# Clearing PSUM banks on TensorE instead of ScalarE in a graph kernel's count stage

### What is the reference?

```python
def gcn_conv(x, src, dst, W, b):          # one of the ten graph products, all over the same edges
    ...
    msgs = h[s] * norm[:, None]
    return segment_sum(msgs, d, num_segments=n) + b
x = layernorm(x + gcn(x))                 # PReLU
x = layernorm(x + sage(sage(x)))          # mean over neighbours, twice
x = layernorm(x + gated_graph(x))         # four rounds: x @ weight, segment_sum, GRU cell
x = layernorm(x + gcn(gcn(x)) * gate + bias)
```

### Which lines change?

ScalarE's clears go. Behind each batch TensorE writes zeros to both banks of the pair after the one in use, by two products of a zero matrix (512 columns each), whether or not that pair has been cleared already. The place comes from the table's first four words of a turn, which now hold the count of pairs in the low bits and the place to clear above them; five more small matmuls in `tables` and five more small VectorE steps of set-up make that. TensorE waits, behind the batch, for the keep of the pair that last used the place.

```diff
@@ scalar
-            def clear(q, half):
-                act.wait_ge(S["win_kept"], q + 1)
-                act.activation(eight(half), ZR.rearrange("p (a b) -> p a b", a=1).broadcast_to([128, QW, WC]),
-                               ACT.Copy).then_inc(S["zeroed"], 1)
...
                 for half in range(RING):
                     keep(three * RING + half, half)
-                    clear(three * RING + half, half)
@@ tensor, tables(g)
-                for t in range(WT):
-                    i = pe.matmul(rows[:, :, 0:RB], QDW[:, t:t + 1],
-                                  CMP[:, t, SB - 1:GS:SB].rearrange("p (r s) -> p r s", s=RB),
-                                  start=t == 0, stop=t == WT - 1, skip_group_check=True)
+                for w in (QDW, RGW):
+                    for t in range(WT):
+                        i = pe.matmul(rows[:, :, 0:RB], w[:, t:t + 1],
+                                      CMP[:, t, SB - 1:GS:SB].rearrange("p (r s) -> p r s", s=RB),
+                                      start=w is QDW and t == 0, stop=w is RGW and t == WT - 1, skip_group_check=True)
@@ tensor, before the rounds
-            i.then_inc(S["zeroed"], RING)
             pe.sem_inc(S["slots_done"], SR)
+            pe.sem_inc(S["win_kept"], RING - 1)
@@ tensor, add_up(turn)
-                    pe.reg_alu(pairs[r], table[r], 1, ALU.max)
+                    pe.reg_alu(nexts[r], table[r], -4 * PLACE, ALU.bitwise_and)
+                    clear = pe.snap(nexts[r], min_val=0, max_val=4 * PLACE * QW * (RING - 1), guaranteed_mod_val=0,
+                                    out_of_modulus=4 * PLACE * QW)
+                    pe.reg_alu(pairs[r], table[r], 4 * PLACE - 1, ALU.bitwise_and)
                     begun = pe.snap(pairs[r], min_val=1, max_val=NQ)
                     pe.wait_ge(S["hot_ready"], turn * RB + r + 1)
-                    pe.wait_ge(S["zeroed"], begun)
                     for i in range(SB):
                         pe.matmul(to[i], LM[:, r, i // 2, :, i % 2], LM[:, r, SB // 2 + i // 2, 0:WC, i % 2],
                                   start=False, stop=False, skip_group_check=True).then_inc(S["slots_done"], 1)
+
+                    pe.wait_ge(S["win_kept"], begun)
+                    for h in range(2):
+                        pe.matmul(places[:, bass.ds(clear + 4 * PLACE * QW // 2 * h, 2048)].bitcast(F32).rearrange(
+                                      "p (a b) -> p a b", a=4), ZZ,
+                                  ZZ.rearrange("p (a b) -> p a b", a=1).broadcast_to([128, 4, 128]),
+                                  start=True, stop=False, skip_group_check=True)
@@ vector, set-up
+            step(dve.tensor_scalar(XG, IWF, 1.0 / (QW * RING), 1.0 / RING - 0.5 + 0.5 / (QW * RING), ALU.mult, ALU.add))
+            step(dve.tensor_scalar(XG, XG, ROUND, ROUND, ALU.add, ALU.subtract))
+            step(dve.scalar_tensor_tensor(XG, XG, float(QW * RING), IWF, ALU.mult, ALU.subtract))
+            step(dve.tensor_scalar(XG, XG, float(QW), -4.0 * PLACE * QW * RING, ALU.is_equal, ALU.mult))
+            step(dve.scalar_tensor_tensor(RGW[:, 0:WT], QDW[:, 0:WT], 4.0 * PLACE * QW, XG, ALU.mult, ALU.add))
```

More of the change, by code:

```diff
@@ L150, in build @@
         IDX = at(27684, 1, I32)
[L151 to L156, removed]
+        SBASE = at(27688, 1)
+        RGW = at(27692, 6, F16, WP)
+        NRD = at(27704, 4, I32, 1)
+        PRE = at(27720, WT, F32, WP)
+        PCOL = at(27740, 1)
+        ZZ = at(27744, 128, F16)
         WCT = pre(0, 12 * D)
@@ L219, in build @@
             "cmp_done tables_mm tables_read idx_ready gather_asked gather_in keys_made wk_ready ck_ready kr_mm kr_kept "
-            "hot_ready slots_done zeroed win_kept "
+            "hot_ready slots_done win_kept "
             "deg_mm deg_plus deg_root dsc_ready upper_done "
@@ L328, in _ @@
             sp.wait_ge(S["wc_kept"], 16)
-            sp.wait_ge(S["win_kept"], -(-FORE * P // (QW * W)))
+            sp.wait_ge(S["win_kept"], RING - 1 + -(-FORE * P // (QW * W)))
             sp.dma_start(DEGR[0], ATX[P:P + 1, :, 0:FORE * P]).then_inc(S["deg_in0"], 16)
-            sp.wait_ge(S["win_kept"], NQ)
+            sp.wait_ge(S["win_kept"], RING - 1 + NQ)
             sp.dma_start(DEGR[1], ATX[P:P + 1, :, FORE * P:N]).then_inc(S["deg_in1"], 16)
@@ L389, in _ @@
                 sp.wait_ge(S[i], total[i])
-        CONST_ALL = 17
+        CONST_ALL = 16
         @block.gpsimd
@@ L404, in _ @@
             const(pool.memset(ZZ, 0.0))
-            const(pool.memset(ZR, 0.0))
             const(pool.memset(ones, 1.0 / HALF))
@@ L719, in _ @@
             step(dve.memset(EPSC, EPS))
-            dve.wait_ge(S["win_kept"], -(-FORE * P // (QW * W)))
+            dve.wait_ge(S["win_kept"], RING - 1 + -(-FORE * P // (QW * W)))
             for b in range(NB - 1):
@@ L748, in _ @@
             degrees(1)
-            dve.wait_ge(S["win_kept"], NQ)
+            dve.wait_ge(S["win_kept"], RING - 1 + NQ)
             loops(1, NB - 1)
@@ L989, in _ @@
             for q in range(2 * RING):
-                i = pe.matmul(ps[q][:, 0:4 * 128].rearrange("p (a b) -> p a b", a=4), ZZ,
+                pe.matmul(ps[q][:, 0:4 * 128].rearrange("p (a b) -> p a b", a=4), ZZ,
                               ZZ.rearrange("p (a b) -> p a b", a=1).broadcast_to([128, 4, 128]),
                               start=True, stop=False, skip_group_check=True)
-            i.then_inc(S["zeroed"], RING)
             pe.sem_inc(S["slots_done"], SR)
+            pe.sem_inc(S["win_kept"], RING - 1)
             turn_keys(0)
@@ L1002, in add_up @@
                 pairs = [pe.alloc_register(f"pe_pairs{rounds_made[0]}_{j}") for j in range(RB)]
+                nexts = [pe.alloc_register(f"pe_next{rounds_made[0]}_{j}") for j in range(RB)]
                 rounds_made[0] += 1
@@ L1207, in _ @@
                     keep(three * RING + half, half)
-                    clear(three * RING + half, half)
             keep(NQ - 4, 0)
-            clear(NQ - 4, 0)
             keep(NQ - 3, 1)
```

### Where does the old version spend its time?

One profiled execution on the slowest core, in us unless ns is written; L12 is line 12 of the kernel. 1 busy time (PEld: TensorE's weight loads), 2 busy tenths in 40 slices (PEclk: granted clock), 3 DMA queues, 4 the chain that ended last, 5 costly groups with the idle time before them and its releaser, 6 DMA issues.

```text
span 1059.1 us, 14969 instructions
## 1 busy us (share of the span) xinstructions
PE 932.2 (88%) x5406; PEld 559.3 (53%) x5407; DVE 546.2 (52%) x1319; ACT 312.1 (29%) x441; POOL 24.3 (2%) x38
## 2 busy tenths in 40 slices
PE   5466665555999999999999999999999999899996
PEld 4365554444456566566445545554565455356454
DVE  8899997666357233256223323331333357534545
ACT  2225789997111110111212212211121234200000
POOL 3110000000000000000000000000000000000000
PEclk9567775555999999999999999999999999999998
DMA  5200000000000000000000000000000000000011
GB/s 133 78 5 10 5 5 5 5 7 5 21 23 23 8 1 1 18 21 25 23 1 1 1 15 1 1 1 15 1 1 23 13 14 22 12 2 1 11 27 32
DMA packets 21173, 16.27 MB, mean 15 GB/s; under 512 B 1404, under 2 KB 20306, under 8 KB 21122
## 3 DMA queue, kind: packets, MB, share of 16 engines
q1 hardware_dynamic: 20370, 14.09, 4.8%
q0 software_dynamic: 752, 1.47, 0.5%
HBM read 10.61 MB, written 4.79 MB: 15 GB/s over the span
## 4 chain that ended last, share of the span: by engine, by line
PE 81%; DVE 8%; ACT 5%; issue 4%; DMA 1%; ACTq 1%; DVEq 0%; SPq 0%
PE windows L1061 55%; PE windows L1018 7%; PE windows L1084 4%; PE windows L1085 4%; DVE arena L656 3%; ACT counts L1187 3%; PE windows L1092 3%; ACT windows L1193 2%; PE windows L1087 2%; PE windows L1086 2%; PE bank L1110 1%; PE windows L1095 1%; PE bank L1120 1%; ACTq L1185 0%; DMA counts<-in_dst 0%
## 5 line engine op out<-in xcount | busy, mean ns | idle before, releaser
L1061 PE MATMUL windows<-counts,arena 125*128 125x500 f16 (+1 forms) x3150 | 610.3, 352 | 5.4 <-DVE arena L740 2.9
L1061 PEld LDWEIGHTS windows<-counts,arena 125*128 125x128 f16 x3150 | 305.9, 97 | 286.9 <-issue 7.9
L1018 PE MATMUL windows<-arena 125*128 125x125 f16 x1088 | 113.9, 285 | 85.1 <-DVE arena L656 41.2
L656 DVE TENSOR_TENSOR arena<-arena 125x2000 f16<-125x2000 f16 x136 | 156.1, 1196 | 31.5 <-PE windows L1018 30.7
L1018 PEld LDWEIGHTS windows<-arena 125*128 125x128 f16 x1088 | 98.0, 131 | 100.2 <-DVE arena L656 78.2
L1187 ACT ACTIVATE counts<-windows 126x1000 f32 (+1 forms) x78 | 79.1, 1014 | 50.0 <-PE windows L1018 49.7
L772 DVE TENSOR_SCALAR arena<-bank 125x512 f16<-125x512 f32 (+1 forms) x21 | 13.3, 634 | 156.1 <-PE bank L1110 156.1
L1248 ACT ACTIVATE arena<-windows 128x500 f32<-128x500 f32 (+1 forms) x42 | 22.6, 538 | 209.2 <-PE windows L1087 129.3
L1193 ACT ACTIVATE windows<-arena 128x1000 f32<-128x1000 f32 x76 | 76.5, 1007 | 2.4
L810 DVE TENSOR_TENSOR arena<-windows,arena 125x512 f32<-125x512 f32 (+1 forms) x14 | 8.9, 634 | 86.8 <-PE windows L1095 86.8
L1084 PE MATMUL windows<-arena 128*128 128x500 f32 (+1 forms) x112 | 51.3, 539 | 1.8 <-DVE arena L837 1.7
(11 more groups left out here) (252 smaller groups left out, 703.5 us busy)
## 6 DMA issues: line engine op xcount, KB each, us to landing
arena<-in_x SPq DMA_DIRECT2D x1, 1562.5 KB
arena<-in_x SPq DMA_DIRECT2D x4, 250.0 KB
x<-arena SPq DMA_DIRECT2D x4, 250.0 KB
arena<-x SPq DMA_DIRECT2D x4, 250.0 KB
out<-arena SPq DMA_DIRECT2D x4, 250.0 KB
counts<-in_edges SPq DMA_DIRECT2D x1, 781.2 KB
edge_keys<-counts SPq DMA_DIRECT2D x1, 781.2 KB
gate_weights<-counts SPq DMA_DIRECT2D x1, 768.0 KB, 8.4
```

The costliest lines, as they stand in the source:

```text
L656: dve.tensor_tensor(LM[:, r, :, 0:P, :], IO2.rearrange("p (a n) k -> p a n k", a=1).broadcast_to([P, SB, P, 2]), key.rearrange("p (j a k) ...
L1018: pe.matmul(to[i], LM[:, r, i // 2, :, i % 2], LM[:, r, SB // 2 + i // 2, 0:WC, i % 2], start=False, stop=False, skip_group_check=True).th ...
L1061: i = pe.matmul(agg, part[:, k, :], AT[:, k, o_:o_ + m], start=k == 0 and q == 0, stop=k == NC - 1 and q == len(pin) - 1)
```

### How long did it take before?

| | |
|---|---|
| time, median of 3 (lowest to highest) | 1061.44 us (1061.31 to 1062.71) |
| the profiled execution: time, span | 1060.91 us, 1059.1 us |
| busy: PE, DVE, ACT | 932.2, 546.2, 312.1 us |
| L656 DVE one-hots of a batch | x136, 156.1 us, mean 1196 ns |
| L1018 PE products of slots | x1088, 113.9 us |
| L1187 ACT keep of a pair | x78, 79.1 us, mean 1014 ns |
| L1193 ACT clear of a pair | x76, 76.5 us, mean 1007 ns |
| chain of waits: first one-hots; last product of the count stage ends | 48.69 us; 255.25 us |

### What was expected?

VectorE bounds the count stage to about 165 us, ScalarE to 255 us, TensorE nearly a limit; at 5.6 to 5.8 us a turn, 136 batches take 194 us, not 207, gaining some 12 us: 1050 us, range 1034 to 1076.

### Faster or slower?

New time over old: 1.0399, so slower.

| | before | after |
|---|---|---|
| time, median (lowest to highest) | 1061.38 us (1060.78 to 1062.71) | 1104.69 us (1101.95 to 1105.67) |
| ratio | | 1.0399, 95% interval 1.0387 to 1.0412 |
| span of the profiled execution | 1059.1 us | 1100.1 us |
| first product of the first big graph product (L1061, now L1079) | 261.48 us | 301.88 us |
| mean turn of 4 batches, early (12 turns) | 5.16 us | 6.90 us |

The change made the kernel 4.0% slower; 1050 us had been predicted. The whole loss lies in the count stage: what follows begins 40.4 us later, of 41.0 us in the spans. TensorE's sequencer is the part that works through its instructions: register arithmetic, register loads and waits, and it hands the products on to the array. A turn is measured here from one long register load of the sequencer to the next; the trace has a record for each of the 34.

A forecast was written before the change was run, and what follows sets the result against it.

The forecast's parts named there:

- the price of the register work: TensorE's turns in the count stage: masks, addresses and five more table products cost 0.2 to 0.4 us a turn.
- reading the gaps only: TensorE's count-stage turn at full clock: 24 and 8 products at 64 ns, gaps of 1.85 and 0.59 us, about 4.5 us.
- Half of the columns would hide in the gaps: Two 512-column clears behind each batch, about 0.45 us, 1.8 us a turn; half of that hides in TensorE's two gaps.
- The late gain: Late count-stage batches, some 45, paced by ScalarE until its clears go, win about 25 us.
- The early loss: Early count-stage batches, up to about 165 us, where VectorE sets the pace, lose about 12 us.
- The clock: Count stage: clears make TensorE busier, about 70%, so its clock, 0.77 early and 0.50 late, is mostly at full level.
- The way to the other side: Clock stays lower for much of the count stage: turn over 7 us, kernel near 1085 us; slower overall given 0.28.

### Why was the prediction wrong?

The forecast was 1050 us, 11 us faster; it took 1104.7 us, outside the range of 1034 to 1076.

- **The main cause: TensorE's sequencer.** The change gives it five more register instructions a batch, among them masks, a move, the offset of the second bank and the wait; each takes about 0.1 us from one start to the next. A batch went from 0.46 to 0.89 us of sequencer time (medians), an early turn of four batches from 5.16 to 6.90 us, and the kernel from 1061.4 to 1104.7 us. With the clears cut from 512 columns to 16 and all register work kept, the kernel still took 1098.9 us (at half the clock early on, which cost the kernel before no pace: one of its turns lay wholly there and took 4.85 us); with about as many columns of zeros (1000 a batch for 1024) but no register work, and ScalarE's clears gone, it took 1074.3 us; with the register work and the table products, but no clearing columns, put into the kernel before, 1095.9 us.
- **The step that failed: the price of the register work.** The prediction put "masks, addresses and five more table products" at 0.2 to 0.4 us a turn. Four times 0.43 us are 1.7 us, four to eight times as much. It had no row behind it; the sequencer's own records in the trace of the kernel before, 0.45 us for the three of a batch, would have given it.
- **The step before it: reading the gaps only.** The prediction put TensorE's turn at 4.5 us, from 32 products and two gaps. It took the gaps, 1.85 and 0.59 us, for the sequencer's time, and the 24 products between them for the array's. The sequencer worked through those as well: its three batches of 0.46 us fit under 1.54 us of products. TensorE's idle time therefore didn't measure how much room it had. By the sequencer's records its turn was 5.16 us, not 4.5. The kernel before stood on two equal limits, VectorE and the sequencer, and there was no room on the second.
- **Half of the columns would hide in the gaps.** The estimate was 0.9 us a turn, about right as an increase for the columns alone. Put into the kernel before they lengthened an early turn from 5.16 to 6.23 us. But they came on top of 5.16 us, not of 4.5: with ScalarE free of clears and no register work added, an early turn took 6.34 us where the sum would give 5.4, and the kernel ended at 1074.3 us, slower than before. So even without the register work the forecast of 1050 us would have been missed by some 24 us.
- **The late gain.** Some 25 us were expected from late batches that no longer wait for ScalarE's clears. ScalarE was freed, and without any clears the kernel took 1040.0 us: 22 us were there to be had. They went into turns of 7.68 us. The sequencer needs 6.9 of them; most of the rest is its wait for the keep, 13 us in 47 batches between 200 and 290 us, of which about 9 us is more than the usual gap. The records show the sequencer itself standing still there, by up to 1.5 us, so it prepared no batch meanwhile. No run moved this wait, so what it costs by itself is not shown.
- **The early loss.** About 12 us had been expected for the early turns; they lost 35 us, as the 1.7 us a turn say for 20 turns.
- **The clock.** Expected "mostly at the full level", and it was: 0.83 and 0.88 of full speed in the two windows, from 0.77 and 0.50. The way to the other side that had been named, a clock that stays low, did not happen. The kernel lost by another way.

The outcome term by term, each the difference of two runs: 1061.4, less 22.1 for ScalarE's clears, plus 34.3 for the columns, plus 30.4 for the register work, the table products and the wait on top of them, is 1104.0 us. Differences of runs that follow on one another add up by themselves; what they show is the size of each. How the last term divides between the three wasn't measured apart. The sequencer's records give the register instructions 0.43 us a batch, 1.7 us a turn, and the table products some 0.4 us once in four turns.

### What carries over to other kernels?

Where addresses come from registers, reckon with the sequencer as an engine of its own: count its register instructions, loads and waits in a loop, at some 0.1 us each here, and hold that sum against the period, whatever the array's idle time says. When an engine's idle time ends in "issue", work added to its array may partly hide there (0.8 of 1.85 us a turn did here), but work added to its instruction stream came out whole (1.7 us of it lengthened the early turns by 1.74). Moving a job from an engine that is the limit in half of a stage to one that takes part in all of it pays for it in all of it.

### What did the runs show of the hardware that was not expected?

- Register instructions of TensorE's sequencer cost the same at either clock: a batch of the kernel before takes it 0.46 us in the median at the full and at the half clock. The Trainium skill, TensorE: Matmul & The Clock Gate, section "Wait — 56ns, not 53.3ns?", says that this sequencer keeps one clock whatever the array does; the trace agrees.
- Loading registers from SBUF is dear: 28 words in 1.87 us, 8 words in 0.59 us, near 67 to 74 ns a word, in every run.
- The sequencer ran ahead of the array by a limited number of instructions. With sixteen products a batch it stood still in nearly every early turn, and 17 products with their weight loads, 34 instructions, were still to begin when it went on. The Trainium skill, Advanced Engine Details and Errata, section "Engine Queue Depths", gives TensorE a depth of 64; by these records the sequencer stopped with fewer waiting.
- Less work can lower the clock: with the clears cut to 16 columns the granted clock fell from 0.83 to 0.50 between 100 and 150 us, and the eight products of a batch took 0.82 us where they had mostly taken 0.48. With 32 columns a batch for 1024, TensorE was still busy 30.94 of these 50 us, from 36.99.
- Sixteen columns were enough to clear a bank. With the starting product of the clear cut from 512 columns to 16 the sums were right; with no clear at all they were not. Leaving the other 496 out gave back 5.8 us.
